# A feed-forward / mamba / feed-forward block on one core: copies moved to VectorE, z's last taps interleaved, three weight tiles ahead

## The edit

Chunk 3's two copies, of dt's rows and of the bf16 parts, go from ScalarE's stream to VectorE's. `copy_c(2)` goes from before the logarithms to step 2 of the scan, behind `copy_z(3)`. On TensorE the first two broadcasts of B stand between the last taps of z. In phase 1 three weight tiles are loaded ahead of the rows, and tile r+3's weights are issued behind the rows of tile r; the list of slots is read once. Two of the four parts of the shared product of chunk 2 in phase 1 stand earlier in TensorE's stream.

```diff
+W_AHEAD = (SLOTS, 3)
...
                     if not known(k) or k:
                         weights(i, r, first)
+                    elif r + W_AHEAD[ph] < SLOTS:
+                        weights(i + W_AHEAD[ph], r + W_AHEAD[ph], value(r + W_AHEAD[ph]))
...
                 sp.wait_ge(plan_ok, ph + 1)
-                for r, first in enumerate(first_slots(0, SLOTS)):
-                    weights(r, r, first)
-                in_order(sp, load, first_slots)
+                firsts = first_slots(0, SLOTS)
+                for r in range(W_AHEAD[ph]):
+                    weights(r, r, firsts[r])
+                in_order(sp, load, lambda k, n: firsts if known(k) and k == 0 else first_slots(k, n))
...
                 soft_exp(0)
-                copy_low(3)
-                copy_high(3)
                 soft_exp(1)
...
                 copy_z(1)
-                copy_c(2)
                 act.preload_act_table_set("natural_log")
...
                     elif s == 2:
                         copy_z(3)
                         act.wait_ge(z_conv, 4)
+                        copy_c(2)
                         copy_c(3)
...
                 split(2)
+                dve.wait_ge(low_ok, 3)
+                dve.wait_ge(x4_ps, 4)
+                nc.vector.tensor_copy(dt_low[0:RANK, 3 * CH:N], bank[5][96:96 + RANK, :]).then_inc(low_ok, 1)
                 one(0)
+                nc.vector.tensor_copy(parts[:, 3 * CH:N], bank[5][0:96, :]).then_inc(hi_ok, 1)
                 one(1)
                 split(3)
...
-                for c in range(2, NCH):
-                    for k in range(TAPS):
-                        conv_z(c, k)
+                for k in range(TAPS):
+                    conv_z(2, k)
+                conv_z(3, 0)
+                conv_z(3, 1)
...
                 broadcast_b(0)
+                conv_z(3, 2)
                 broadcast_b(1)
+                conv_z(3, 3)
                 scan_steps(sums)
...
                 route(1, 2)
+                shared_fc(1, 2, (0,))
...
                 route(1, 3)
+                shared_fc(1, 2, (1,))
                 shared_proj(1, 1, (0,))
                 ranks(1, 3)
                 shared_proj(1, 1, (1, 2, 3))
-                shared_fc(1, 2)
+                shared_fc(1, 2, (2, 3))
```

## The program it belongs to

```python
x = x + 0.5 * ffn(layernorm(x))      # phase 0
x = x + mamba(layernorm(x))
x = x + 0.5 * ffn(layernorm(x))      # phase 1
# ffn: gelu(x Wfc_s + b) Wproj_s + b, plus the top 2 of 8 experts of each row,
#      each gelu(x Wfc[e] + b) Wproj[e] + b, weighted by the renormalised softmax
# mamba:
xz = x @ W_in;  x, z = split(xz)
x = gelu(conv4(x));  z = gelu(conv4(z))
dt, B, C = split(x @ W_xproj, [8, 24])          # 8, 16 and 16 columns
delta = softplus(dt @ W_dt + b_dt)
h = exp(delta * A) * h + delta * B * x          # 16 states, along 2048 rows
y = sum over states of h * C + x * D
out = concat(y, z) @ W_out
```

## Baseline

| what | value |
|---|---|
| median of 3 runs | 452.88 us (452.83 to 453.36) |
| profiled execution, its time | 453.1 us |
| its span | 451.3 us, 8267 instructions |
| TensorE busy | 361.1 us (80%) |
| VectorE busy | 279.8 us (62%) |
| GpSimd busy | 262.7 us (58%) |
| ScalarE busy | 225.5 us (50%) |
| mean granted TensorE clock | 0.943 |

### One profiled run, no edit

How to read it: one execution, slowest core, us unless ns; L and a number is a source line. 1 busy time by engine, 2 the same in 40 slices (tenths; PEclk the granted TensorE clock), 3 DMA queues, 4 the chain that set the end, 5 groups by cost and what they waited for, 6 DMA issues and landing times. The chain is left out here.

```text
span 451.3 us, 8267 instructions
## 1 busy us (share of the span) xinstructions
PE 361.1 (80%) x2186; PEld 260.0 (58%) x2187; DVE 279.8 (62%) x778; ACT 225.5 (50%) x555; POOL 262.7 (58%) x275
## 2 busy tenths in 40 slices
PE   2899949999995089956787979888689699899950
PEld 1737739999995033312242433433576599899940
DVE  5558104444443669799999999999664144344424
ACT  3444516656664166977344436436543266456520
POOL 6577724545544330469987768999866043555540
PEclk9999959999999579999997999999999899999985
DMA  7613722776770500186799894665025546767708
GB/s 233 210 52 100 241 68 69 202 202 198 185 218 31 186 0 12 25 139 143 192 159 158 171 143 119 153 153 126 30 67 149 170 121 170 212 180 196 208 17 276
DMA packets 48017, 64.16 MB, mean 142 GB/s; under 512 B 7362, under 2 KB 24536, under 8 KB 47984
## 3 DMA queue, kind: packets, MB, share of 16 engines
q1 hardware_dynamic: 43296, 55.30, 49.9%
q0 software_dynamic: 4544, 8.47, 5.3%
q10 hardware_dynamic: 144, 0.00, 0.0%
HBM read 52.91 MB, written 11.75 MB: 143 GB/s over the span
## 5 line engine op out<-in xcount | busy, mean ns | idle before, releaser
L524 POOL DMA_INDIRECT back<-slot_y,slot_x x78 | 76.7, 983 | 97.7 <-DVE slot_y L1067 80.2
L703 ACT ACTIVATE place<-bank,place 128x128 f32<-128x128 f32 x312 | 89.3, 369 | 87.5 <-PE bank L1394 87.5
L583 POOL TENSOR_TENSOR place<-place 128x512 f32<-128x512 f32 x64 | 80.6, 1277 | 17.1 <-DVE place L1226 15.0
L1513 PE MATMUL bank<-place,ident 128*128 128x512 f32 x128 | 72.6, 651 | 18.5 <-POOL place L583 18.0
L1409 PE MATMUL bank<-wproj,place 128*128 x624 | 84.0, 278 | 1.9 <-ACT place L703 1.7
L1394 PE MATMUL bank<-place 128*128 128x128 f32 x624 | 85.2, 282 | 0.2 <-DVE place L1055 0.2
L1226 DVE TENSOR_TENSOR_SCAN place<-bank,place 128x512 f32<-128x512 f32 x64 | 79.9, 1256 | 0.4 <-ACT bank L859 0.4
L1394 PEld LDWEIGHTS bank<-place 128*128 128x128 f32 x624 | 78.6, 198 | 0.8 <-DVE place L1055 0.8
L1409 PEld LDWEIGHTS bank<-wproj,place 128*128 128x128 f32 x624 | 76.2, 193 | 3.7 <-issue 3.5
L508 POOL DMA_INDIRECT slots<-rows,slot x64 | 63.7, 996 | 23.1 <-issue 17.1
L859 ACT ACTIVATE bank<-back_sb,a_neg 128x512 f32<-128x512 f32 x64 | 43.7, 687 | 41.8 <-DVE place L1226 41.5
(11 more groups left out here) (151 smaller groups left out, 408.4 us busy)
## 6 DMA issues: line engine op xcount, KB each, us to landing
place<-in_L_ffn_Wfc_b_dram SPq DMA_DIRECT2D x78, 258.0 KB
place<-bc_rows_dram SPq DMA_DIRECT2D x64, 256.0 KB, 3.9
slot_x<-slots SPq DMA_DIRECT2D x78, 65.0 KB
back_sb<-back SPq DMA_DIRECT2D x8, 512.0 KB, 5.4
b_sb<-bc_rows_dram SPq DMA_DIRECT2D x5, 256.0 KB, 3.9
back<-slot_y,slot_x POOLq DMA_INDIRECT x78, 3.3
slots<-pad_rows SPq DMA_DIRECT2D x16, 65.0 KB, 2.0
xres<-_attn_hidden_states_dram SPq DMA_DIRECT2D x4, 256.0 KB, 4.1
```

What stands on the lines that cost most here:

```text
L524: pool.indirect_dma_start(out=back_dram[:, :], out_offset=bass.IndirectOffsetOnAxis(ap=slot_x[:, r, ID:ID + 1].bitcast(I32), axis=0), in_= ...
L583: pool.tensor_tensor(seen[:, s % 4, :], state[:, n, :], c_sb[:, s % 4, :], ALU.mult).then_inc(seen_ok, 1)
L703: ins = nc.scalar.activation(slot_h[:, r % NEAR, h, :], bank[FC_BANK[r % NEAR]][:, h * P:(h + 1) * P], ACT.Gelu_apprx_tanh, bias=slot_w[:, ...
L1513: nc.tensor.matmul(bank[SUM_BANK[c % 2]][:, :], ident[:, :], seen[:, s % 4, :], start=False, stop=(n == STATES - 1)).then_inc(summed, 1)
```

## A guess before measuring

The prediction took the scan's first steps, paced by VectorE with GpSimd close behind, and the wait before the second phase's expert tiles to decide: 452.9 + 2.7 - 1.7 = 453.9 us, range 452.0 to 455.3.

## Timing with the edit

The edit cost 0.62% of the run time.

The changed kernel took 456.13 us in the median (455.72 to 456.49, 4 runs) beside 452.97 us before (452.83 to 453.36, 4 runs): the ratio is 1.0062 with a 95% interval of 1.0039 to 1.0084, so it is slower by 0.6%, 3.2 us. The profiled execution has a span of 454.7 us, 3.4 us more than before.

What follows compares the result with a forecast made beforehand.

Steps and rivals of the forecast that it cites:

- the delay of the scan: Scan's first steps: GpSimd's late first read-out shifts its sequence and B's broadcast, so the scan ends about 2.7 us later.
- the gain at the expert start: Wait before the second phase's expert tiles: an earlier send gains 2.3 us, 0.6 given back, net 1.7 us.
- SyncE's order: Scan's first steps: SyncE issues no C load before chunk 2 is saved, so the first goes out at about 195.4.
- The size of the delay: First C load lands 3.1 us after issue at best, 4.1 median; first read-out near 198.7 instead of 195.96.
- No slack to absorb it: Scan: GpSimd has no early gap and VectorE no slack behind B's broadcast at 231.66, so some 2.7 us pass on.
- VectorE 0.6 us sooner at the first scan: First scan: chunk 3's two copies leave ScalarE (0.59 us each), so VectorE reaches it some 0.6 us sooner.
- The expert start, 2.3 us for the send: Before the expert tiles: with three weight tiles in front the last send lands in 2.7 us, not 4.99, gaining 2.3.
- given back at the second tile's rows: Expert start: tile 1's rows now follow another weight tile, which gives back some 0.6 us.
- After it TensorE sets the pace, so this arrives at the end: After the expert start: TensorE sets the pace, so the net gain of 1.7 us reaches the kernel's end.
- The prediction's way to 452.5 us: Strongest way to no slowdown: C's first loads land at their fastest and TensorE's start gains 2.3 us or more.

## Afterwards

### Why the prediction missed its size

The forecast was 453.9 us, slower by 0.2%, with a range up to 455.3; measured were 456.1 us. The main cause of the outcome: C's copy of chunk 2 on ScalarE moved behind the scan's first decays, SyncE's in-order stream waits for that copy to store it before it issues the first C load, and so the first GpSimd read-out starts 4.2 us later (200.19 instead of 195.96 us). With the copy alone put back in the changed kernel the time is 452.2 us; with the copy alone moved in the kernel before it is 456.7 us; and with the copy late, but the store moved behind the first loads, it is 452.8 us. The profiles agree: from the first scan's start to the last send pass 156.8 to 157.2 us in the three kernels whose loads wait for the late copy, and 152.3 to 153.6 us in the three whose loads don't.

The prediction had this mechanism. What failed is the size of its two terms: the delay of the scan, put at 2.7 us, was 3.9, and the gain at the expert start, put at 1.7 us at the end, was 0.5 in the profiled execution, from the scan's end to the last addition.

- **SyncE's order.** The prediction said that no C load goes out before chunk 2's rows are copied, and that this delays the first read-out. That was right: in the changed kernel the loads start at 195.74, right after the copy, before they started at 189.50. The Trainium skill's page "DMA: Bandwidth & Descriptors" ("Anatomy of one DMA — SWDGE (gpsimd) path") says that DMA engines don't wait on semaphores and that any such wait is on the issuing sequencer, before dispatch. The traces agree: the loads that follow the store's wait in SyncE's stream went out only when it ended, at 195.74, and at 188.97 once the store was moved.
- **The size of the delay.** This is the term that was mis-sized. The prediction let the loads out at 195.4 and counted 3.3 us for the first to land, near the best of the loads before (3.1 us, median 4.1): a first read-out at 198.7, 2.7 us later. Measured were an issue at 195.74 and 4.45 us to the read-out: 0.34 and 1.15 us more, 4.23 us in all. In the two other kernels whose loads wait for the late copy, the first load took 4.30 us (the copy alone moved) and 3.94 us (eight weight tiles ahead again). So the landing was to be taken near the median of 4.1 us, not near the best.
- **No slack to absorb it.** GpSimd has no gap in its first 32 us of read-outs, so the shift goes on to TensorE's broadcasts, which stand behind the sums of the read-outs, and to VectorE. Right: VectorE waits 2.98 us once in the first steps, is 3.89 us late at the product that already waited before, and 3.87 us at the scan's end. Only some 0.3 of the 4.2 us are made up, where GpSimd's first gap shrinks from 0.97 to 0.65 us. The term was 2.7 us and measured 3.9.
- **VectorE 0.6 us sooner at the first scan.** This step failed, though the sum made no use of it. Allowing for the 0.28 us by which the changed execution was late long before this stretch, it was 0.15 us sooner. ScalarE gave up two copies of 0.59 us, but VectorE took two of 0.69, and one of its later operations, `one(1)`, grew from 0.43 to 0.99 us: it began 0.40 us earlier than before and ended 0.16 us later.

```profile
184.29 1.26 POOL L542 TENSOR_TENSOR place<-place 128x512 f32<-128x512 f32 x1 [20.70 <-DVE place L1137]
...
184.85 0.99 DVE L1137 TENSOR_SCALAR place<-place 128x512 f32<-128x512 f32 x1
```

  These rows of the timeline after show it starting at 184.85, in the midst of a GpSimd product (184.29 to 185.55), and ending 0.29 us behind that product's end. Before, it began at 185.25, just as that product ended, and GpSimd was idle while it ran. The Trainium skill's page "SBUF — State Buffer" ("Who interferes with whom") says that `tensor_scalar`, copies and casts can enter a mode that needs the port pair shared with GpSimd, and that whichever starts first keeps it for its whole instruction. The rows agree with that. In the other three kernels with the two copies on VectorE (C's copy put back, the store moved, eight weight tiles ahead) the operation also began 0.56 or 0.57 us into such a product and ended 0.29 or 0.30 us behind its end, even where the product took 1.55 us; in the kernel before with C's copy alone moved, it again began as the product ended, and took 0.43 us.
- **The expert start, 2.3 us for the send.** With three weight tiles ahead in place of eight, the last send was to land in 2.7 us. Right in kind, too large in the changed kernel: it landed in 3.30 instead of 4.99 us, 1.7 us sooner. With C's copy put back it landed in 2.86 us and with the store moved in 2.63, both with three tiles; with eight, the copy alone moved or the three tiles undone, it took 5.08 and 5.45. So the estimate wasn't far off. Some was given back at the second tile's rows, as forecast: from the last send to the first product the changed kernel gained 1.2 us, where the prediction had 1.7.
- **"After it TensorE sets the pace, so this arrives at the end".** This step failed in the profiled execution. The first product is 2.57 us later than before and the last one 3.16 us; TensorE waited 0.8 us for a later tile's weights, where it had waited 0.2 us before. Of the 1.2 us some 0.6 are left at the last product, and less than 0.4 at the last addition. Such waits are no mark of the three tiles: in the other two kernels with three there was none and 1.2 us, in the other two with eight 1.2 us each. How much of the gain reaches the end stays open. With eight weight tiles ahead again the kernel took 455.8 us, beside 456.1 with three, and that difference isn't resolved. The profiles lean toward a gain: from the last send to the last addition the three kernels with three tiles took 1.3 us less on average than the three with eight. With C's copy put back, the rest of the change together is worth between a gain of 1.9 us and a loss of 0.1 (ratio 0.9959 to 1.0002); its other parts were not measured one by one.

So the sum was +2.7 - 1.7 = +1.0 us, and the profiled executions show +3.9 - 0.5 = +3.4. Both terms erred toward the faster side: the loss was taken near the best landing, and the gain at the expert start was carried to the end in full. The prediction's way to 452.5 us doesn't come out of its own figures either: with the loads at their fastest (2.5 us lost) and the full 2.3 us gained, 452.9 us become 453.1; only a gain of 2.9 us would give 452.5.

### What to carry to other kernels

Before moving a copy later, look for every stream that waits for it, and for what stands behind that wait: here a store that nobody needed for 30 steps held back loads that were needed at once, and moving the store in the issuing stream took the loss away (452.8 instead of 456.1 us). An engine that is not the bottleneck, but has no gap, passes a late start on: here 3.9 of 4.2 us. For a transfer that newly ends a wait count the median landing, not the minimum: here the first load took 3.9 to 4.5 us, at a median of 4.1 and a minimum of 3.1 before.

### What the runs showed of the hardware

TensorE's clock fell in the scan's first steps. The view by stretches (length; busy time and number of instructions of TensorE, its weight loads, VectorE, ScalarE and GpSimd; granted clock; DMA share; GB/s) of the changed kernel:

```profile
190.00:194.00 4.00, 2.44 (x7) 0.86 (x5) 3.32 (x7) 3.54 (x6) 1.36 (x2) 1.00 0.00 0
194.00:198.00 4.00, 2.14 (x5) 0.88 (x5) 4.00 (x6) 3.18 (x7) 0.00 (x0) 0.67 0.31 66
198.00:202.00 4.00, 1.44 (x3) 0.49 (x2) 3.15 (x4) 1.83 (x3) 1.81 (x2) 0.50 1.02 136
202.00:206.00 4.00, 4.00 (x7) 1.06 (x7) 1.82 (x2) 0.02 (x1) 4.00 (x4) 0.55 1.00 162
```

And of the kernel with the store moved behind the first loads:

```profile
194.00:198.00 4.00, 2.90 (x5) 1.14 (x5) 4.00 (x6) 2.94 (x5) 2.63 (x3) 0.50 0.93 146
198.00:202.00 4.00, 4.00 (x9) 1.71 (x8) 3.94 (x5) 1.38 (x2) 4.00 (x4) 0.70 0.45 141
```

In the kernel before the granted clock was 1.00 in all of 190 to 210 us. After, it was down to 0.50, the lower of its two levels (1.2 GHz), in 198 to 202 us; TensorE had been busy for 2.44 and 2.14 us in the two stretches of 4 us ahead of that, beside 2.76 and 2.26 us before; what made the clock fall here and not there isn't shown. The second fence speaks against this as the cause of the loss: there the clock was at 0.50 too, though for a shorter time, yet VectorE was busy for all but 0.06 of the 8 us, and the time was that of the kernel before. In the changed kernel GpSimd, whose late start is passed on, works without a gap from 200.19 to 232.12 us, at the low clock as behind it.
